# Attention: the first head group's queries and the late normalisation move beside its key tiles

**Profiler page.** The page is one execution under the profiler, slowest core; times in us unless marked ns, Lnnn a source line. Parts: engine busy times, 40 slices in busy tenths (PEclk is TensorE's granted clock), DMA queues, the critical chain, the costliest instruction groups (busy, mean ns, idle before and its releaser), DMA issues. The chain is left out here.

```text
span 3853.9 us, 102021 instructions
## 1 busy us (share of the span) xinstructions
PE 3121.3 (81%) x42750; PEld 1550.8 (40%) x42750; DVE 2596.0 (67%) x2285; ACT 2021.9 (52%) x3476; POOL 1909.9 (50%) x976
## 2 busy tenths in 40 slices
PE   4767777878787777756999899989898989289897
PEld 1224444434343444323443334333434342257665
DVE  6259999999999999976555655565556553644412
ACT  1275556666666555523665565646565756442320
POOL 1269888988899898951240124022402140334432
PEclk9889999998999989987999999999999999689998
DMA  5611111121111111121012201120212010345444
GB/s 199 199 58 57 48 57 50 43 60 60 57 57 53 57 54 51 31 73 48 1 29 70 55 1 47 52 55 1 60 39 55 1 26 29 125 130 171 151 143 118
DMA packets 169451, 257.40 MB, mean 67 GB/s; under 512 B 81600, under 2 KB 128616, under 8 KB 165944
## 3 DMA queue, kind: packets, MB, share of 16 engines
q1 hardware_dynamic: 157120, 219.82, 19.0%
q0 software_dynamic: 11392, 31.02, 2.6%
q10 hardware_dynamic: 504, 0.05, 0.0%
HBM read 152.29 MB, written 79.27 MB: 60 GB/s over the span
## 5 line engine op out<-in xcount | busy, mean ns | idle before, releaser
L742 PE MATMUL ps<-prod,ident 32*32 32x504 f32 x17472 | 928.0, 642 | 255.7 <-issue 179.1
L679 DVE TENSOR_TENSOR prod<-ps,win 128x3584 f32<-128x3584 f32 x280 | 1054.3, 3790 | 93.2 <-PE ps L742 49.9
L1035 POOL TENSOR_TENSOR phk<-kv 128x768 f32<-128x768 f32 (+1 forms) x200 | 347.9, 1742 | 1088.6 <-ACT kv L1124 997.8
L742 PEld LDWEIGHTS ps<-prod,ident 32*32 32x32 f32 x17472 | 377.8, 108 | 463.5 <-issue 414.2
L1166 ACT ACTIVATE phq<-ps 128x896 f32<-128x896 f32 x448 | 384.2, 917 | 200.0 <-PE ps L1432 199.2
L457 POOL TENSOR_TENSOR y<-a1w,x2w 128x1568 f32<-128x1568 f32 x98 | 346.1, 3538 | 132.5 <-PE ps L723 115.5
L466 POOL TENSOR_TENSOR ex<-lg,mx 128x1568 f32<-128x1568 f32 x98 | 345.2, 3544 | 16.0 <-DVE mx L665 15.8
L1432 PE MATMUL ps<-qst,sel 96*128 96x448 bf16 x1120 | 291.9, 364 | 25.9 <-ACT phq L1166 7.2
L561 ACT ACTIVATE ps<-ex 128x448 f32<-128x448 f32 x280 | 148.4, 533 | 291.8 <-DVE prod L679 291.8
L1266 DVE TENSOR_TENSOR phk<-ps,kv 128x1280 f32<-128x1280 f32 (+1 forms) x200 | 295.6, 1481 | 2.6 <-ACT ps L1128 1.5
L483 POOL TENSOR_TENSOR osb<-ex,win 128x1792 f32<-128x1792 f32 x70 | 273.5, 3908 | 22.7 <-PE ps L742 22.7
(11 more groups left out here) (259 smaller groups left out, 5362.7 us busy)
## 6 DMA issues: line engine op xcount, KB each, us to landing
win<-planes SPq DMA_DIRECT2D x14, 2480.0 KB, 9.1
pf<-pf_dram SPq DMA_DIRECT2D x392, 55.1 KB
qst<-qsp SPq DMA_DIRECT2D x96, 196.0 KB, 4.6
planes<-stage SPq DMA_DIRECT2D x7, 1984.0 KB, 7.1
xs<-in_x SPq DMA_DIRECT2D x8, 1568.0 KB, 22.0
conv_dram<-osb SPq DMA_DIRECT2D x56, 224.0 KB, 4.8
t<-in_x SPq DMA_DIRECT2D x28, 448.0 KB, 4.0
xn<-conv_dram SPq DMA_DIRECT2D x28, 448.0 KB, 6.9
```

The source lines that it names most:

```text
L679: v.tensor_tensor(o, w, xw, ALU.mult).then_inc(prod_ready, 1)
L742: mm = pe.matmul(ps[32 * h:32 * h + 32, 4 + r, 0:DENC], diag(ident, r), x[32 * r:32 * r + 32, h].rearrange("p s w -> p (s w)"), start=begi ...
L1035: pool.tensor_tensor(phk[j % 2][0:r, :, ROT_V * DH:FLIN].rearrange("p h (r i) -> p h r i", i=DH), ki.unsqueeze(2).broadcast_to([r, HPG, RO ...
```

**Old kernel.**

| | before |
|---|---|
| time, median of 3 runs | 3860.49 us |
| profiled execution, its own time | 3855.67 us |
| its span | 3853.9 us |
| PE busy | 3121.3 us (81%) |
| DVE busy | 2596.0 us (67%) |
| ACT busy | 2021.9 us (52%) |
| POOL busy | 1909.9 us (50%) |
| granted clock of PE, mean | 0.924 |

**Reference program.**

```python
def _L1_attn_ref(x, qkv_w, qkv_b, proj_w, proj_b):   # x is _ln_t(t), 4 x 3136 x 256, 8 heads of 32
    qkv = x @ qkv_w.T + qkv_b
    qkv = qkv.reshape(B, N, 3, H, dh)
    q, k, v = (qkv[:, :, 0], qkv[:, :, 1], qkv[:, :, 2])
    scores = jnp.einsum('bnhd,bmhd->bhnm', q, k) * scale
    t = jnp.square(scores + C_SHIFT)
    attn = t / jnp.sum(t, axis=-1, keepdims=True)
    out = jnp.einsum('bhnm,bmhd->bnhd', attn, v).reshape(B, N, D)
    return out @ proj_w.T + proj_b
...
t = t + _L1_attn_ref(_ln_t(t), ...)
```

**Patch.** The queries of head group 0 no longer run ahead of the keys. Their chunks are projected at key tiles 0, 1, 6, 7, 12, 13 and 15 of that group (`Q_AT`), all into PSUM bank 3; the scalar engine splits a chunk one tile later and casts its middle part three tiles later, and GpSimd, not the vector engine, does the two subtractions, two and four tiles later. The late two chunks of the normalisation are spread too: the residual sum at tiles 1 and 5, the mean at 2 and 8, the mean of squares at 4 and 10 (both into bank 3, one after the other), the reciprocal and the scaling at tiles 7 and 13. The mean and the mean of squares now count separately in `s_stat`. The queries of head group 1 stay where they were, without their `hg` argument. Core of the diff:

```diff
+Q_AT = [0, 1, 6, 7, 12, 13, 15]
+LATE_SUM_AT = [1, 5]
+LATE_MEAN_AT = [2, 8]
+LATE_SQ_AT = [4, 10]
...
+        self.late = late[:, 0:CT]
...
+    def average(self, pe, o, rows):
+        for k in range(CH):
+            mm = pe.matmul(o, self.avg[:], rows[:, k], start=(k == 0), stop=(k == CH - 1))
+        mm.then_inc(self.s_stat, 1)
...
+    def late_mean(self, pe, n, c):
+        self.average(pe, self.late, self.t[:, :, self.ch(c)])
+
+    def late_mean_sq(self, pe, n, c):
+        pe.wait_ge(self.s_sq_done, n * NCT + c + 1)
+        pe.wait_ge(self.s_cent, n * NCT + c + 1)
+        self.average(pe, self.late, self.sq[c % 2][:])
...
+    def variance(self, v, n, c):
+        v.wait_ge(self.s_stat, 2 * (n * NCT + c) + 2)
         v.wait_ge(self.s_m2_done, n * NCT + c + 1)
         self.until(v, self.s_xn_done, n, c, 1)
-        v.tensor_tensor(self.var[c % 2][:], self.mean_sq, self.m2[c % 2][:], ALU.subtract).then_inc(self.s_var_done, 1)
+        v.tensor_tensor(self.var[c % 2][:], self.late if c >= EARLY else self.mean_sq, self.m2[c % 2][:], ALU.subtract).then_inc(self.s_var_done, 1)
+
+    def subtract(self, v, n, c):
+        v.wait_ge(self.s_m2_done, n * NCT + c + 1)
+        mean = self.late if c >= EARLY else self.mean
         v.tensor_tensor(self.xn[:, :, self.ch(c)], self.t[:, :, self.ch(c)],
-                        self.mean.unsqueeze(1).broadcast_to([P, CH, CT]), ALU.subtract).then_inc(self.s_cent, 1)
+                        mean.unsqueeze(1).broadcast_to([P, CH, CT]), ALU.subtract).then_inc(self.s_cent, 1)
+
...
         def query_bank(hg, c):
-            return c % 2 if hg == 0 else 6 + c % 2
+            return 3 if hg == 0 else 6 + c % 2
...
+                    if hg == 0:
+                        if j - 2 in Q_AT:
+                            rest(b, Q_AT.index(j - 2))
+                        if j - 4 in Q_AT:
+                            low(b, Q_AT.index(j - 4))
+
+            def rest(b, c):
+                n = b * HG * NCT + c
+                pool.wait_ge(qh_done, n + 1)
+                if c >= 2:
+                    pool.wait_ge(ql_done, n - 1)
+                pool.tensor_tensor(qr[c % 2][:], at[:, 0, ch(c)], qsp[:, 0, ch(c)], ALU.subtract).then_inc(qr_done, 1)
+
+            def low(b, c):
+                pool.wait_ge(qm_done, b * HG * NCT + c + 1)
+                pool.tensor_tensor(qsp[:, 2, ch(c)], qr[c % 2][:], qsp[:, 1, ch(c)], ALU.subtract).then_inc(ql_done, 1)
 
...
+            def split(b, hg, c):
+                bank = ps[:, query_bank(hg, c), 0:CT]
+                act.wait_ge(q_mm, b * HG * NCT + hg * NCT + c + 1)
+                if hg > 0 and c == 0:
+                    act.wait_ge(qst_in, 16 * (b * HG * 3 * HPG + 3 * HPG))
+                act.activation(at[:, hg, ch(c)], bank, ACT.Identity, bias=bq_s[:, hg:hg + 1])
+                act.activation(qsp[:, 0, ch(c)], bank, ACT.Identity, bias=bq_s[:, hg:hg + 1]).then_inc(qh_done, 1)
...
+            def beside_keys(b, j):
+                for e in range(2):
+                    if j == LATE_SUM_AT[e] + 1:
+                        square(b, EARLY + e)
+                    if j == LATE_MEAN_AT[e] + 1:
+                        norm.mean2(act, b, EARLY + e)
+                    if j == LATE_SQ_AT[e] + 2:
+                        norm.std(act, b, EARLY + e)
+                if j - 1 in Q_AT:
+                    split(b, 0, Q_AT.index(j - 1))
+                if j - 3 in Q_AT:
+                    middle(b, 0, Q_AT.index(j - 3))
...
+            def beside_keys(b, j):
+                for e in range(2):
+                    if j == LATE_SUM_AT[e]:
+                        residual(b, EARLY + e)
+                    if j == LATE_MEAN_AT[e] + 1:
+                        norm.subtract(v, b, EARLY + e)
+                    if j == LATE_SQ_AT[e] + 1:
+                        norm.variance(v, b, EARLY + e)
+                    if j == LATE_SQ_AT[e] + 3:
+                        norm.scale(v, b, EARLY + e)
...
-            def queries(b, hg):
+            def query(b, hg, c):
+                for k in range(CH):
+                    mm = pe.matmul(ps[:, query_bank(hg, c), 0:CT], wq_s[:, k, hg, :], xn[:, k, ch(c)], start=(k == 0), stop=(k == CH - 1))
+                mm.then_inc(q_mm, 1)
+
...
+            def beside_keys(b, j):
+                for e in range(2):
+                    if j == LATE_MEAN_AT[e]:
+                        pe.wait_ge(qh_done, b * HG * NCT + 2 * e + 2)
+                        pe.wait_ge(tsum, b * NCT + EARLY + e + 1)
+                        norm.late_mean(pe, b, EARLY + e)
+                    if j == LATE_SQ_AT[e]:
+                        norm.late_mean_sq(pe, b, EARLY + e)
+                if j in Q_AT:
+                    c = Q_AT.index(j)
+                    if c in (2, 4):
+                        pe.wait_ge(norm.s_var_done, b * NCT + EARLY + c // 2)
+                    elif c > 0:
+                        pe.wait_ge(qh_done, b * HG * NCT + c)
+                    pe.wait_ge(norm.s_xn_done, b * NCT + c + 1)
+                    query(b, 0, c)
...
+                    if hg == 0 and (j == 0 or chunk_of(j) > chunk_of(j - 1)):
+                        pe.wait_ge(norm.s_xn_done, b * NCT + chunk_of(j) + 1)
...
+                    if hg == 0:
+                        beside_keys(b, j)
...
             def body(b, more):
-                queries(b, 0)
```

More of the change, by code:

```diff
@@ L812, in tile_rows, with chunk_of, __init__ @@
     return min(P, S - j * P)
+def chunk_of(j):
+    return (j * P + tile_rows(j) - 1) // CT
 class Norm:
-    def __init__(self, ctx, nc, tag, t, xn, avg, eps, banks):
+    def __init__(self, ctx, nc, tag, t, xn, avg, eps, banks, late):
         def sb(name, shape):
@@ L851, in square @@
     def square(self, act, n, c):
-        self.until(act, self.s_stat, n, c, 1)
+        v = n * NCT + max(c - 1, 0)
+        if not (isinstance(v, int) and v <= 0):
+            act.wait_ge(self.s_stat, 2 * v)
         act.activation(self.sq[c % 2][:], self.t[:, :, self.ch(c)], ACT.Square).then_inc(self.s_sq_done, 1)
+    def average(self, pe, o, rows):
+        for k in range(CH):
+            mm = pe.matmul(o, self.avg[:], rows[:, k], start=(k == 0), stop=(k == CH - 1))
+        mm.then_inc(self.s_stat, 1)
     def stats(self, pe, n, c):
@@ L857, in stats, with center @@
         self.until(pe, self.s_cent, n, c, 0)
-        for k in range(CH):
-            pe.matmul(self.mean, self.avg[:], self.t[:, k, self.ch(c)], start=(k == 0), stop=(k == CH - 1))
+        self.average(pe, self.mean, self.t[:, :, self.ch(c)])
         pe.wait_ge(self.s_sq_done, n * NCT + c + 1)
-        for k in range(CH):
-            mm = pe.matmul(self.mean_sq, self.avg[:], self.sq[c % 2][:, k, :], start=(k == 0), stop=(k == CH - 1))
-        mm.then_inc(self.s_stat, 1)
+        self.average(pe, self.mean_sq, self.sq[c % 2][:])
+    def late_mean(self, pe, n, c):
[4 more added lines that the diff above has]
+        self.average(pe, self.late, self.sq[c % 2][:])
     def mean2(self, act, n, c):
-        act.wait_ge(self.s_stat, n * NCT + c + 1)
-        act.activation(self.m2[c % 2][:], self.mean, ACT.Square).then_inc(self.s_m2_done, 1)
-    def center(self, v, n, c):
+        act.wait_ge(self.s_stat, 2 * (n * NCT + c) + 1)
+        act.activation(self.m2[c % 2][:], self.late if c >= EARLY else self.mean, ACT.Square).then_inc(self.s_m2_done, 1)
+    def variance(self, v, n, c):
+        v.wait_ge(self.s_stat, 2 * (n * NCT + c) + 2)
         v.wait_ge(self.s_m2_done, n * NCT + c + 1)
         self.until(v, self.s_xn_done, n, c, 1)
-        v.tensor_tensor(self.var[c % 2][:], self.mean_sq, self.m2[c % 2][:], ALU.subtract).then_inc(self.s_var_done, 1)
+        v.tensor_tensor(self.var[c % 2][:], self.late if c >= EARLY else self.mean_sq, self.m2[c % 2][:], ALU.subtract).then_inc(self.s_var_done, 1)
+    def subtract(self, v, n, c):
+        v.wait_ge(self.s_m2_done, n * NCT + c + 1)
+        mean = self.late if c >= EARLY else self.mean
         v.tensor_tensor(self.xn[:, :, self.ch(c)], self.t[:, :, self.ch(c)],
-                        self.mean.unsqueeze(1).broadcast_to([P, CH, CT]), ALU.subtract).then_inc(self.s_cent, 1)
+                        mean.unsqueeze(1).broadcast_to([P, CH, CT]), ALU.subtract).then_inc(self.s_cent, 1)
+    def center(self, v, n, c):
+        self.variance(v, n, c)
+        self.subtract(v, n, c)
     def std(self, act, n, c):
@@ L945, in attention_stage @@
         rd = [sb(f"rd{k}", [P, CT]) for k in range(2)]
-        norm = Norm(ctx, nc, "a", t, xn, avg, eps, ps[:, 6:8])
+        norm = Norm(ctx, nc, "a", t, xn, avg, eps, ps[:, 6:8], ps[:, 3])
         avg_in = sem("avg_in2")
@@ L1085, in square @@
                 norm.square(act, n, c)
-            def queries(b, hg):
-                if hg == 0:
-                    square(b, EARLY)
-                for c in range(NCT):
[L1091 to L1097, removed]
-                    if c >= 1:
[L1099 to L1110, removed]
```

(47 more changed lines are left out.)

**Effect.** Run time went down by 1.7%.

| | before | after |
|---|---|---|
| time, median | 3860.77 us (8 runs, 3853.97 to 3865.1) | 3797.03 us (8 runs, 3785.93 to 3800.87) |
| profiled execution, its own time | 3855.67 us | 3798.44 us |
| its span | 3853.9 us | 3796.6 us |

The ratio after to before is 0.9832, with a 95% interval of 0.982 to 0.9845: faster by 63.7 us by the medians. The forecast was 3809 us, 51.5 us faster.

A forecast was written before the change was run, and what follows sets the result against it. PE was taken to bound the key tiles: 55.3 us of tiles, 11.2 of query chunks, 6.7 of statistics, 4 of fill and 2 of waits make 79.3 a batch, 13.2 less; four batches save 53 us, forecast 3809, range 3797 to 3828.

The forecast's parts named there:

- what bounds the stretch: Last output projection to end of head group 0's key tiles: PE bounds the tiles, 53.98 of 55.27 us busy, 2.24 us each.
- GpSimd's load: Key-tile stretch: 1.74 us a tile plus 14 subtractions of 1.0 us, 43 + 14 = 57 us a batch, which fits.
- The way to a slower kernel that it named: GpSimd's mixed bf16 and f32 subtractions at 3 us each stall PE in nearly every tile: about 3890 us; chance of slower 0.04.
- the stacking transfers: After the last query chunk: 8.7 us to issue, about 5 to land, beginning near tile 19 and just ending in time.
- the sum for the stretch: Per batch: tiles 55.3 us, query chunks 11.2, late statistics 6.7, fill some 4, small waits 2: about 79.3, 13.2 less.
- The groups of matmuls among the tiles: PE work put beside the key tiles: seven query chunks at 1.6 us, 11.2 us, and two late statistics at 3.3, 6.7.
- The fill of the pipeline: Start of the key-tile stretch: some 4 us a batch to fill the pipeline, added to the tiles' 55.3 us.
- 2 us of small waits: Key-tile stretch after the change: small waits add 2 us a batch to the sum of about 79.3 us.
- One batch stood for four: One batch's stretch of 92.55 us, shortened by 13.2 us, was multiplied by four batches to give 53 us.
- the 53 us of its own sum: Whole kernel: four batches at 13.2 us saved each give 53 us.

**Why the prediction was right in its mechanism and short in its size.**

**The main cause.** Before, PE stood behind a serial chain at the head of each batch: for the last two chunks of the normalisation a sum, statistics, a reciprocal of 2.95 us each and a scaling on the vector engine, with the splitting of the queries between them. The change lays this chain and the queries beside 25 key tiles that PE paces. Over the four batches' stretches from the last output projection to the end of head group 0's key tiles, PE's idle time fell from 56.75 to 14.89 us and its busy time, for the same matmuls, from 315.53 to 293.34, as less waiting also meant less running at half clock: together 64.05 us, against 63.7 us between the medians (3860.77 to 3797.03, ratio 0.9832, 0.982 to 0.9845). Most of it hangs on the late normalisation: with it put back ahead of the tiles and the queries left beside them, the kernel took 3852.24 us, and 55 us of the gain were gone. What moving the queries gives by itself was not measured.

**Right: what bounds the stretch.** The prediction said that PE paces the tiles, that its waits for the vector engine and its half-clock work go, and that the work of the other engines fits beside the tiles. For the batch that it was worked out from it had 92.55 us before and 79.3 after; that batch went from 92.62 to 78.99. That these two agree so well is partly luck: the sum was about 1 us too low ahead of the first key matmul, where PE still ran the first query chunk partly at half clock, and about 1 us too high from there on.

**Right: GpSimd's load.** It put a subtraction at 1.0 us, from the rate of GpSimd's larger product, and the load of a batch's stretch at 57 us; the trace has 1.04 and 57.5. The way to a slower kernel that it named, 3 us for each subtraction, did not come. It also had GpSimd 1.4 us behind PE over tiles 14 to 19 (16.4 us against 15); at tile 18 PE waits 0.75 us for it. With the subtractions back on the vector engine the kernel took 3804.65 us, so who does them is worth at most some 4 to 8 us, not the gain.

**Right: the stacking transfers.** The twelve DMAs that stack the split queries must end before the scalar engine overwrites their source. The prediction said that they would just do so with the last query chunk at tile 15. The scalar engine waited 3.1 us for them in all. With that chunk at tile 20 it waited 44.7 us and the kernel took 3842.39 us.

**Wrong: the size.** Forecast were 3809 us, 51.5 us faster, in a range from 3797 to 3828. The measured ratio makes it 3795.6 us (0.9832 of 3860.49), just below the range; the median, 3797.03 us, stands at its lower end. The step that failed is the sum for the stretch, 79.3 us a batch after and 13.2 us saved; the stretches came to 77.06 us on average and saved 16.0.

- The groups of matmuls among the tiles (six query chunks, four averages) were priced by their length, 1.6 us and more, 16.3 us in all. They overlap their neighbours by their ends and add 1.5 us each, 15.0: 1.3 us a batch too much.
- The fill of the pipeline was counted partly twice. The tiles' 55.3 us began at a projection 1.5 us ahead of the first key matmul, and 4 us of fill and 1.6 us for the first query chunk stood beside them, 7.1 us in all. Measured are 6.4 us on average (8.0 in the second batch, 4.5 in the fourth): 0.7 us too much.
- The "2 us of small waits" were about right: two new waits in each batch, 0.82 us for the scalar engine and 0.75 for GpSimd, lengthen their tiles by 1.7 us. With them the 70.67 us from the first to the last key matmul are 53.9 of tiles, 15.0 of groups, 1.7 of waits and 0.1 of half clock.
- One batch stood for four: it took 92.62 us before, the average was 93.07, and the other three had more work at half clock (78.46 to 81.20 us of busy time against 77.10).

Together that is 2.2 us a batch for the stretch after and 0.5 for the one before, 11 us in all, the difference between 4 x 13.2 and 64.05. The forecast of 3809 us also took off 1.5 us less than the 53 us of its own sum. The range then reached 12 us below the forecast and 19 above, although these terms leaned to the slow side.

**Not in the prediction: the share of the clock.** Filler matmuls in the waits of the kernel before raised the granted clock of the stretches from between 0.91 and 0.94 to between 0.98 and 1.00 and took 20.0 us off the busy time of the real matmuls there, but only 9.6 us off the time. The change took 22.2 us off that busy time; read alone, that row would give the clock about twice what it is worth while the chain still stands.

**What to carry to other kernels.**

Where a serial chain of another engine stands ahead of a stage that PE paces, spread its links over that stage, each a tile or more behind what it needs; the stretch then costs little more than PE's own work at full clock (here 1.7 us of new waits in 77). Price a group of matmuls that goes between others from start to start (1.5 us here) and not by its length in the profile (1.67). Find the deadline of what the spread work feeds (here transfers that must end before their source is overwritten) and place the last link ahead of it. Size such a sum over all repetitions of the stretch, and let each term start where the one before it ends.

**What the runs showed of the hardware.**

Operations of the vector engine with both inputs in SBUF were held up by GpSimd. A subtraction of 128x448 took it 0.62 us while GpSimd was idle, but a median of 1.27 us (up to 2.16) beside the key products. Timeline of the kernel with the subtractions back on the vector engine, and of the kernel after at a scaling, which took 1.09 us in the kernel before:

```profile
2549.31 1.74 POOL L1065 TENSOR_TENSOR phk<-kv 128x768 f32<-128x768 f32 x1 [2.84 <-ACT kv L1157]
2550.26 1.27 DVE L1268 TENSOR_TENSOR qr<-at,qsp 128x448 f32<-128x448 f32 x1
```

```profile
2174.17 1.03 POOL L1078 TENSOR_TENSOR qr<-at,qsp 128x448 f32<-128x448 f32 x1
2174.27 1.88 DVE L919 TENSOR_TENSOR xn<-xn,lvar1a 128x896 f32<-128x896 f32 x1
```

In both, the vector engine's operation ends 0.5 and 0.95 us after GpSimd's (2551.05 and 2175.20 us), a little less than its own length behind it. The product of the key tiles, which has one input in PSUM, kept its 1.48 us beside GpSimd in every kernel. The Trainium skill, "SBUF — State Buffer", section "SBUF: two separate sides", says that a vector-engine operation with two SBUF inputs and a GpSimd operation that reads SBUF exclude each other for a whole instruction; the trace agrees, 1.88 us being the rest of GpSimd's 1.03 us and then 0.95.

Such a hold-up stands ahead of one of the two new waits of PE in the kernel after. The scaling of 1.88 us keeps the vector engine from the next key tile (L1299), and the tile's matmul waits:

```profile
2190.73 2.94 DVE L915 RECIPROCAL lvar0a<-lvar0a 128x448 f32<-128x448 f32 x1
2193.70 1.88 DVE L919 TENSOR_TENSOR xn<-xn,lvar0a 128x896 f32<-128x896 f32 x1
2195.51 0.28 DVE L1299 TENSOR_TENSOR kv<-ps,bk_s 128x128 f32<-128x128 f32 x1
...
2197.29 1.19 PE L1479 MATMUL ps<-phk,kv 128*32 128x288 f32 x16 [0.82 <-ACT phk L1182]
```

With the scaling at its 1.09 us the wait would nearly vanish, by an estimate from these rows (0.8 us less of 0.82); no run shows it.

PE ran at half clock (3.35 us for what takes 1.67) behind an idle time of 5.96 us, but not behind every wait: behind 1.94 us of idle time in the kernel with filler matmuls, the same query chunk took 1.77 us in the first batch and 3.15 us in the second. How much of its work runs so differs between batches of one execution: 77.10 to 81.20 us of busy time for the same matmuls before, at a granted clock of 0.91 to 0.94.
